# One 32-bit matmul in place of three of halves in the product that gathers the slots

### What does this kernel compute?

```python
x = x + attention(layernorm(x), ctx)              # per sample 112 tokens x 256
x2 = layernorm(x)                                 # the routing input
se = layernorm(slot_embeds) * scale
logits = einsum('bnd,esd->bnes', x2, se)          # 112 tokens x 1024 slots
dispatch = softmax(logits, axis=tokens)
combine  = softmax(logits, axis=slots)
slots = einsum('bnd,bnes->besd', x2, dispatch)    # the gather
gate = gelu(einsum('besd,edf->besf', slots, Wg) + bg)
up   = einsum('besd,edf->besf', slots, Wu) + bu
eout = einsum('besf,efo->beso', gate * up, Wd) + bd
x = x + einsum('bns,bso->bno', combine, eout)
```

### Which lines change?

The halves of dispatch and of x2 go away. ScalarE copies the transposed dispatch out of PSUM as plain 32-bit numbers, VectorE no longer subtracts, GpSimd no longer splits x2, and each gather product is one matmul of plain 32-bit operands. Each sample's x2 gets columns of its own. The order of everything else in each engine's program is the same. The diff, without its lists of semaphores:

```diff
-    disp_hi, disp_lo = both((kv_hi, kv_lo), IC * MP, ES, rows=N)
+    disp = kv_plain[0:N, 0, IC * MP:IC * MP + ES]
...
-    x2 = cols(shared, 1280, D, rows=N)
+    x2 = [cols(shared, 1280 + b * D, D, rows=N) for b in range(B)]
...
         def gather_slots(b, u):
-            pe.wait_ge(s_d_lo, 2 * b + u // 2 + 1)
-            pe.wait_ge(s_x2_lo, b + 1)
+            pe.wait_ge(s_disp, 2 * b + u // 2 + 1)
             c, columns = u % 2, slice(u // 2 * 512, u // 2 * 512 + 512)
-            toks = slice(c * P, c * P + P)
-            product(take_turn("s", b, u), [(x2_hi[b][:, toks], x2_lo[b][:, toks], disp_hi[:, columns], disp_lo[:, columns])]
-                    ).then_inc(s_made, 1)
+            pe.matmul(take_turn("s", b, u), x2[b][:, c * P:c * P + P], disp[:, columns], start=True, stop=True
+                      ).then_inc(s_made, 1)
...
-        def dispatch_hi(b, half):
+        def dispatch_copy(b, half):
             act.wait_ge(s_d_t, 2 * b + half + 1)
             if b > 0:
                 act.wait_ge(s_made, turn("s", b - 1, 2 * half + 1))
-            copy(disp_hi[:, half * 512:half * 512 + 512], bank(LOGIT_BANKS[b][half], N)).then_inc(s_d_hi, 1)
+            copy(disp[:, half * 512:half * 512 + 512], bank(LOGIT_BANKS[b][half], N)).then_inc(s_disp, 1)
...
         def routing_input(b):
             dve.wait_ge(s_rs, b + 1)
             dve.wait_ge(s_x1g, b + 1)
-            need(dve, s_x2_lo, b)
-            need(dve, s_x2T_t, b)
-            dve.scalar_tensor_tensor(out=x2, in0=res, scalar=rstd[0:N, b:b + 1], in1=b_row[:],
+            dve.scalar_tensor_tensor(out=x2[b], in0=res, scalar=rstd[0:N, b:b + 1], in1=b_row[:],
                                      op0=ALU.mult, op1=ALU.add).then_inc(s_x2, 1)
...
-        def dispatch_lo(b, half):
-            dve.wait_ge(s_d_hi, 2 * b + half + 1)
-            columns = slice(half * 512, half * 512 + 512)
-            lower(disp_lo[:, columns], bank(LOGIT_BANKS[b][half], N), disp_hi[:, columns]).then_inc(s_d_lo, 1)
...
-        def split_x2(b):
-            pool.wait_ge(s_x2, b + 1)
-            pool.tensor_copy(x2_hi[b], x2).then_inc(s_x2_hi, 1)
-            pool.wait_ge(s_x2_hi, b + 1)
-            pool.tensor_tensor(x2_lo[b], x2, raw(x2_hi[b]), ALU.subtract).then_inc(s_x2_lo, 1)
...
         expert_lo(0, GATE)
         one_over_std(0)
-        split_x2(0)
         expert_lo(0, UP)
         expert_lo(0, DOWN)
         one_over_std(1)
-        split_x2(1)
         expert_lo(1, GATE)
```

More of the change, by code:

```diff
@@ L156, in build @@
     res = cols(shared, 1024, D, rows=N)
-    x2 = cols(shared, 1280, D, rows=N)
+    x2 = [cols(shared, 1280 + b * D, D, rows=N) for b in range(B)]
     x_in = cols(shared, 1536, B, D, rows=N)
-    flat_ctxT = tuple(half[:].rearrange("p c m -> p (c m)") for half in (ctxT0_hi, ctxT0_lo))
     ctxT_hi, ctxT_lo = zip((ctxT0_hi, ctxT0_lo), both(flat_w, 8 * PIECE, DC, MP))
-    x2_hi, x2_lo = zip(both(flat_ctxT, 0, D, rows=N), both((kv_hi, kv_lo), ES, D, rows=N))
     gate = cols(shared, 0, 2, F)
@@ L201, in build @@
     s_dve_passed, s_pool_passed = sem("dve_passed"), sem("pool_passed")
-    s_x2_hi, s_x2_lo = sem("x2_hi_ready"), sem("x2_lo_ready")
     s_xb, s_acc = sem("x_plus_bo_ready"), sem("acc_ready")
@@ L219, in build @@
     s_dispT = sem("dispT_ready")
-    s_d_t, s_d_hi, s_d_lo = sem("disp_t"), sem("disp_hi_ready"), sem("disp_lo_ready")
+    s_d_t, s_disp = sem("disp_t"), sem("disp_ready")
     s_csum = sem("comb_by_expert_ready")
@@ L510, in transpose_x2 @@
             for c in range(DC):
-                mm = pe.transpose(x2T_in(b)[:, c * N:c * N + N], x2[:, c * P:c * P + P], ident[0:N, 0:N])
+                mm = pe.transpose(x2T_in(b)[:, c * N:c * N + N], x2[b][:, c * P:c * P + P], ident[0:N, 0:N])
             mm.then_inc(s_x2T_t, 1)
@@ L919, in _ @@
         dispatch_exps(0, 1)
-        dispatch_hi(0, 0)
-        dispatch_hi(0, 1)
+        dispatch_copy(0, 0)
+        dispatch_copy(0, 1)
         dispatch_exps(1, 0)
@@ L924, in _ @@
         slots_hi(0, 1)
-        dispatch_hi(1, 0)
+        dispatch_copy(1, 0)
         slots_hi(0, 2)
@@ L936, in _ @@
         hidden_gate(0)
-        dispatch_hi(1, 1)
+        dispatch_copy(1, 1)
         combine_hi(0, 0)
@@ L1263, in _ @@
         normalise_dispatch(0, 1)
-        dispatch_lo(0, 0)
         copy_logits(1)
         slot_max(1, 0)
-        dispatch_lo(0, 1)
         slot_max(1, 1)
@@ L1271, in _ @@
         slots_lo(0, 1)
-        dispatch_lo(1, 0)
         slots_lo(0, 2)
@@ L1281, in _ @@
         sum_by_expert(0)
-        dispatch_lo(1, 1)
         combine_lo(0, 0)
```

### What did one profiled run look like?

One profiled execution on the slowest core, in us unless ns is written; L12 is line 12 of the kernel. 1 busy time (PEld: TensorE's weight loads), 2 busy tenths in 40 slices (PEclk: granted clock), 3 DMA queues, 4 the chain that ended last, 5 costly groups with the idle time before them and its releaser, 6 DMA issues.

```text
span 205.7 us, 3694 instructions; the slowest of 8 cores (202.4 to 205.7 us)
## 1 busy us (share of the span) xinstructions
PE 170.2 (83%) x1000; PEld 143.3 (70%) x1000; DVE 145.9 (71%) x240; ACT 135.6 (66%) x262; POOL 105.8 (51%) x87
## 2 busy tenths in 40 slices
PE   3159699983997969889967989899999999999942
PEld 3158667762887867666746777678898989898832
DVE  0063298699876745889673999998888879796433
ACT  0086337871768636659899978675888888886330
POOL 4048579996562586500759344422654646466100
PEclk9999999996699988999999999999999999999996
DMA  4359997000170297210062588776748898910001
GB/s 104 118 177 231 116 223 247 2 0 3 33 273 0 57 328 218 72 45 3 0 197 84 150 288 295 210 226 209 288 130 284 259 321 286 321 40 0 0 3 45
DMA packets 21543, 30.27 MB, mean 147 GB/s; under 512 B 1722, under 2 KB 12250, under 8 KB 21524
## 3 DMA queue, kind: packets, MB, share of 16 engines
q1 hardware_dynamic: 21252, 29.51, 48.0%
q10 hardware_dynamic: 272, 0.52, 1.1%
HBM read 29.80 MB, written 0.23 MB: 146 GB/s over the span
## 4 chain that ended last, share of the span: by engine, by line
PE 48%; DVE 13%; DMA 10%; issue 9%; ACT 8%; POOL 8%; SPq 2%; ACTq 1%; DVEq 0%; POOLq 0%
PE banks L382 13%; PE banks L384 12%; PE banks L383 12%; DMA weights_raw<-in_L_ffn_slot_embeds 6%; DMA shared<-in_ctx 4%; POOL weights_raw L1387 4%; DVE keys_values_lo L969 3%; PE banks L648 3%; PE banks L636 3%; ACT keys_values_hi L716 3%; PE banks L481 2%; DVE weights_lo L969 2%; ACT weights_hi L716 2%; DVE slots_lo L969 2%; POOL weights_raw L1398 1%
## 5 line engine op out<-in xcount | busy, mean ns | idle before, releaser
L1358 POOL TENSOR_TENSOR weights_lo<-weights_raw,weights_hi 128x1024 fp32r<-128x1024 f32 x22 | 58.3, 2660 | 42.5 <-ACT weights_hi L716 42.5
L716 ACT ACTIVATE weights_hi<-weights_raw 128x1024 fp32r<-128x1024 f32 (+1 forms) x53 | 53.5, 1038 | 2.8 <-PE banks L384 2.6
L969 DVE TENSOR_TENSOR keys_values_lo<-banks,keys_values_hi 64x256 fp32r<-64x256 f32 (+4 forms) x64 | 33.3, 531 | 24.3 <-ACT keys_values_hi L716 23.2
L716 ACT ACTIVATE keys_values_hi<-banks 64x256 fp32r<-64x256 f32 (+4 forms) x64 | 29.4, 469 | 29.7 <-PE banks L384 22.9
L969 DVE TENSOR_TENSOR weights_lo<-weights_raw,weights_hi 128x1024 fp32r<-128x1024 f32 (+1 forms) x27 | 41.5, 1537 | 1.7 <-ACT weights_hi L716 1.7
L382 PE MATMUL banks<-weights_hi,keys_values_hi 128*128 128x256 f32 (+1 forms) x76 | 22.0, 290 | 4.4 <-DVE keys_values_lo L969 3.8
L384 PE MATMUL banks<-weights_hi,slots_lo 128*128 128x512 f32 x64 | 25.2, 394 | 0.0
L383 PE MATMUL banks<-weights_lo,slots_hi 128*128 128x512 f32 x64 | 25.2, 393 | 0.0
L382 PE MATMUL banks<-weights_hi,slots_hi 128*128 128x512 f32 x64 | 25.1, 392 | 0.0
L384 PE MATMUL banks<-weights_hi,keys_values_lo 128*128 128x256 f32 (+1 forms) x76 | 21.3, 280 | 0.0
L383 PE MATMUL banks<-weights_lo,keys_values_hi 128*128 128x256 f32 (+1 forms) x76 | 21.2, 279 | 0.0
(11 more groups left out here) (164 smaller groups left out, 384.1 us busy)
## 6 DMA issues: line engine op xcount, KB each, us to landing
weights_raw<-in_L_ffn_Wg SPq DMA_DIRECT2D x16, 512.0 KB, 6.1
weights_raw<-in_L_ffn_Wu SPq DMA_DIRECT2D x16, 512.0 KB, 5.3
weights_raw<-in_L_ffn_Wd SPq DMA_DIRECT2D x16, 512.0 KB, 5.9
weights_raw<-in_L_ffn_slot_embeds SPq DMA_DIRECT2D x1, 1024.0 KB, 11.9
weights_raw<-in_L_xattn_Wk ACTq DMA_DIRECT2D x1, 512.0 KB, 8.3
weights_raw<-in_L_xattn_Wq SPq DMA_DIRECT2D x1, 512.0 KB, 5.3
weights_raw<-in_L_xattn_Wv SPq DMA_DIRECT2D x1, 512.0 KB, 7.0
weights_raw<-in_L_xattn_Wo SPq DMA_DIRECT2D x1, 512.0 KB, 9.5
```

The source lines that it names most:

```text
L716: return act.activation(dst, src, ACT.Copy, **kw)
L969: return dve.tensor_tensor(dst, src, raw(hi), ALU.subtract)
L1358: pool.tensor_tensor(w_lo[:, at, :], wraw[:, at, :], raw(w_hi[:, at, :]), ALU.subtract).then_inc(s_ws_lo_pool[piece], 1)
```

### What were the times without the change?

| What | Value |
|---|---|
| time, median of 3 | 207.11 us (206.94 to 208.41) |
| profiled execution | 207.3 us, span of the slowest core 205.7 us |
| spans of the 8 cores | 202.4 to 205.7 us, granted TensorE clock 0.956 to 0.980 |
| TensorE matmuls busy | 170.2 us (83%) |
| VectorE busy | 145.9 us (71%) |
| ScalarE busy | 135.6 us (66%) |
| GpSimd busy | 105.8 us (51%) |
| DMA | 30.27 MB, mean 147 GB/s |
| last link of the chain, by engine | TensorE 48%, VectorE 13%, DMA 10%, issue 9%, ScalarE 8%, GpSimd 8% |
| TensorE idle ahead of the first transposes of dispatch (L532) | 0.86 us |
| GpSimd's cast and subtraction of x2, each (L1403, L1405) | 0.40 us and 0.73 us |

### What did the forecast say?

The gather stage's end was taken as set by a chain between engines, not TensorE's arithmetic. Contention 0.6 plus subtractions 0.1 less later products 0.1 gave 0.6 us, from 207.1 to 206.5 us, range 205.4 to 207.8.

### What happened to the run time?

Run time went up by 2.4%.

| | before | after |
|---|---|---|
| time, median of 4 | 207.76 us (206.94 to 208.75) | 213.33 us (212.28 to 217.0) |
| ratio to before | | 1.0244, 95% interval 1.0138 to 1.035 |
| profiled execution | 207.3 us | 213.47 us |
| span of the slowest core | 205.7 us | 211.8 us |
| mean span of the 8 cores | 204.2 us | 208.3 us |

The change made the kernel slower by 2.4%. The forecast was 206.5 us, in a range to 207.8. Two of the four executions of the changed kernel, at 213.19 and 217.0 us, in which the cores of one die ran at a lower granted clock than the others, are in the median but not in the ratio, which counts 213.47 and 212.28. Repeated on another occasion, the changed kernel came to 211.94 us beside 207.06 of the kernel before, ratio 1.0232 (1.0192 to 1.0272).

The account below looks back on a forecast made before the run.

Parts of the forecast that it names:

- The step that failed: Gather stage, GpSimd: weight subtraction starts 1.2 to 2 us earlier, about 80.5, ending about 82.9, ahead of normalisation at 84.22.
- this 0.6 us: First normalisation, VectorE: 0.60 us less without GpSimd's weight subtraction beside it, passing through the ScalarE chain to the experts.
- The sizes of the product: Gather stage, TensorE: plain product 0.93 us against 0.70, 0.23 more for each of eight, 1.8 us in all.
- slack: Gather stage, TensorE: most of the products' added 1.8 us falls into time filled by filler matmuls.
- The subtractions: Gather stage, VectorE: four dropped subtractions of 0.69 us, mostly beside the chain, counted 0 to 0.3 us.
- The strongest way to the slower side: Gather products delay the slots' split, all 1.8 us enters the chain, nothing gained: 208.9 us; slower by over 1%, chance 0.04.

### Why was the prediction wrong?

**The main cause of the slowdown is an operation that the prediction did not look at.** When GpSimd no longer splits the routing input x2, it no longer waits for it either. Its next weight subtraction, 2.35 us long, therefore begins about 0.2 us ahead of VectorE's routing input, which reads two tensors from SBUF, as the subtraction does. VectorE's operation takes 2.43 us in place of 0.48 on all eight cores and for both samples, 1.95 us twice, on the way that everything behind has to go: TensorE waits 1.80 and 1.93 us for it. With nothing but GpSimd's two waits for x2 put back the changed kernel took 206.7 us, 0.999 of the time before (0.996 to 1.0019); with the split of x2 only moved behind the subtraction, the kernel before, which has no plain gather product, took 210.27 us, 1.016 of the time before (1.008 to 1.024). With one of the two waits put back the ratio was 1.0104, between none (1.0232 in the same comparison) and both.

**The step that failed** is the one in which the weight subtraction, freed of the cast and the subtraction of x2 ahead of it, would start at about 80.5 us and be over before the normalisation of dispatch at 84.22. It is over before the normalisation (83.36 to 85.71 us against 88.69 in the changed kernel). But the routing input of the second sample started at 80.72 us in the kernel before, inside that same interval, and the prediction asked only which VectorE operation the subtraction would leave, not which ones it would now meet. It had just read off that a VectorE operation with two SBUF inputs stretches from 0.63 to 1.23 us beside this subtraction. The routing input is of the same kind. Its hold was put at nothing without a reason; it measured 1.95 us, for each of the two samples (in the kernel before the first one's routing input is at 72.41 us).

**What the step was worth** is in part shown. The normalisation fell from a mean of 1.14 us over the eight cores to 0.62 in all of them, where 0.60 less was forecast for one core. That this 0.6 us would pass on to the experts is borne out by few cores. With the waits put back, the stretch from the first routing input to the first expert came to 24.75 us, 0.58 less than before, but 0.43 of that lies between the two routing inputs (7.53 against 7.96 us), ahead of this normalisation, and only 0.15 behind the second (17.22 against 17.37). Two cores of each kernel came to the normalisation 3.19 or 3.20 us after the second routing input. The next normalisation followed 5.58 us after that routing input in the kernel before, and 4.95 and 4.96 with the waits put back, 0.62 sooner. On the other six there was no gain in the mean (5.62 us before, 5.75 with the waits put back).

**The two holds and the time.** Against the kernel with both waits, the changed kernel has a stretch longer by 3.85 us (28.60 less 24.75), and two holds of 1.95 us make 3.90. Against the kernel before it is 3.27 us longer, in the repeated profile 3.60 us. The time grew by more: 5.1 us in the first comparison (212.88, the mean of the two executions counted, less 207.76) and 4.9 in the second (211.94 less 207.06). In the second, the mean span of the eight cores grew from 203.6 to 207.8 us, 4.2 us, over the executions counted, and the slowest core lay 2.5 us above that mean in place of 1.9. So some 0.6 us lie in which core ends last, and another 0.6 us are not placed. In the first profile a lower clock late on four cores adds to it, and its cause is open.

**The sizes of the product** were nearly right. The prediction priced a plain product at 0.93 us against 0.70. The trace shows two matmul records for a product and 0.87 us from its start to the next matmul, where the three passes had taken 0.79 in that place, so the difference is 0.08 to 0.17 us where 0.23 was forecast. The Trainium skill, page "FP8 and Floating Point Precision", section "TensorE Precision Notes", gives true FP32 four passes; 0.87 us is 3.8 times the 0.23 us between two passes, so the trace agrees. With the waits put back, the dearer products, the four missing subtractions and the shorter normalisation together left the time within 0.4% of before, and the stretch from the second normalisation to the fourth, in which most of the products lie, took 11.50 us where it had taken 11.51 (means of 8 cores). That bears out that the price lies in slack, but what the product alone costs was not measured.

**The subtractions** of VectorE (0.69 us each) were forecast to give 0 to 0.3 us, as they lie beside a busy ScalarE. Three of the four fell in that same stretch, which changed by 0.01 us together with the dearer products. So together the two came to nothing; the share of each was not measured.

**The strongest way to the slower side** was named as the dearer product, up to 208.9 us. It was the wrong rival. The right one could be worked out from the trace of the kernel before: two routing inputs, each held for the length of a weight subtraction, about 2 us each.

**The rule behind it.** In the traces the held operation waits for about the rest of the other one. When the routing input of the changed kernel began at 73.72 us, 2.15 us were left of GpSimd's subtraction (73.52 to 75.87), and it took 1.95 us more than the 0.48 it needs. In the kernel before, 0.75 us were left (to 84.97) when the normalisation began at 84.22, and it took 0.60 more than 0.63. With the split of x2 moved behind the subtraction, 2.02 us were left at the second routing input, and it took 1.82 more. The hold also goes the other way: among the experts GpSimd's subtraction took 3.70 us in place of 2.39 on one core, while VectorE's of 1.21 us ran beside it unheld. VectorE's operations that read one operand from PSUM kept their time beside the same subtraction: the 112x512 subtraction took 0.69 us at 102.5 us, inside GpSimd's subtractions (99.86 to 104.58), and 0.69 us at 93.3 with GpSimd idle, in the kernel before. The Trainium skill, page "SBUF — State Buffer", section "Who interferes with whom", says that VectorE's second SBUF input comes through the read interface that it shares with GpSimd, and that whoever issues first has it for the whole instruction while the other fully blocks. The trace agrees on the block: 1.95 us were added to a 0.48 us operation, as good as all that was left of the other. The order is not to be read from recorded starts: GpSimd's lay 0.20 us ahead of the routing input that was held, and 0.21 us ahead of the VectorE subtraction that was not.

### What carries over to other kernels?

A step that is removed takes its waits along. Before deleting one, ask what its wait kept from starting, and look in the trace for what lies in the interval into which the next long instruction of that engine moves. Between VectorE and GpSimd a short critical VectorE operation with two SBUF inputs should be kept in front of a long GpSimd subtraction that reads SBUF. Here a wait of 0.86 us on GpSimd, which is off the critical path there, saved 1.95 us on VectorE, twice.

### What did the runs show of the hardware that was not expected?

**With the holds goes a lower clock in the mean.** Over 70 to 90 us the mean granted clock of the cores was 0.93 in both kernels without holds and 0.85 to 0.87 in all with them. On the slowest core of the changed kernel TensorE was idle for 1.80 and 1.25 us just ahead of the attention's output, and the granted clock from 77 to 82 us was 0.66. But on the slowest core of the kernel before it was idle for 1.72 us in the same place, and both cores have 0.91 over the 20 us, so the difference comes from other cores. What the clock alone is worth was not separated from the holds.

**The same hold decides 2 us among the experts.** On most cores one expert's pair of subtractions runs as in the timeline of core 1 of the repeated changed kernel, on a few as on core 2. Core 1:

```profile
130.57 2.39 POOL L1342 TENSOR_TENSOR weights_lo<-weights_raw,weights_hi 128x1024 fp32r<-128x1024 f32 x1 [3.87 <-ACT weights_hi L711]
...
130.92 3.12 DVE L964 TENSOR_TENSOR weights_lo<-weights_raw,weights_hi 128x1024 fp32r<-128x1024 f32 x1
...
135.74 1.20 DVE L964 TENSOR_TENSOR weights_lo<-weights_raw,weights_hi 128x1024 fp32r<-128x1024 f32 x1
```

Core 2:

```profile
131.99 3.70 POOL L1342 TENSOR_TENSOR weights_lo<-weights_raw,weights_hi 128x1024 fp32r<-128x1024 f32 x1 [4.01 <-ACT weights_hi L711]
...
132.20 1.21 DVE L964 TENSOR_TENSOR weights_lo<-weights_raw,weights_hi 128x1024 fp32r<-128x1024 f32 x1
...
135.22 1.55 DVE L964 TENSOR_TENSOR weights_lo<-weights_raw,weights_hi 128x1024 fp32r<-128x1024 f32 x1
```

GpSimd's subtraction takes 2.39 us on core 1 and VectorE's is held, 3.12 us. On core 2 it is GpSimd's that is held, 3.70 us, and VectorE's takes 1.21, though GpSimd's recorded start is the earlier one there too, by 0.21 us. Counted from the first expert's transposes, core 2 is 1.4 us ahead four experts later and 1.96 us ahead one expert after that (30.94 against 32.90 us), and stays there. The five cores that came from the first expert to the end in 105.2 to 105.4 us, this one and the four of the kernel with its split moved, are the only ones in any of the profiles on which that GpSimd subtraction took 3.69 to 3.73 us; the others mostly took 107.1 to 107.6. What decides which engine is held was not tried.
